# Top-1 experts without hidden-row transposes, fetched first matrices, gathered residual rows, earlier fetches at block ends

### Which function is being tuned?

```python
def _L2_attn_ref(x, Wq, bq, Wk, bk, Wv, bv):          # H = 256
    ...
    attn = jnp.einsum('blh,bmh->blm', q / hidden, k)
    attn = jnp.where(eye[None, :, :], mask_value, attn)
    attn = jax.nn.softmax(attn, axis=-1)
    return jnp.einsum('blm,bmh->blh', attn, v)

def _L2_ffn_ref(hidden_states, Wr, br, W1, W2):       # H, FFN, E = 256, 1024, 8
    x = hidden_states.reshape(-1, h)
    route = jax.nn.sigmoid(x @ Wr + br)
    max_prob = jnp.max(route, axis=1, keepdims=True)
    max_ind = jnp.argmax(route, axis=1)
    for e in range(n_experts):
        mask = (max_ind == e)[:, None].astype(x.dtype)
        y = jax.nn.gelu(x @ W1[e], approximate=False) @ W2[e]
        out = out + mask * y
    out = out * max_prob
    ...

def _L3_attn_ref(x, Wq, Wk, Wv, Wo, q_phase_angle, alibi_log_slopes):
    # 16 heads of 64, 4 key/value heads, q rotated by a phase, causal scores with a slope
    ...

def _L3_ffn_ref(x, W_sw, b_sw, W1, b1, W2, b2):       # E = 8, capacity 333 rows each
    ...
    buf = buf.at[routes, pos_safe].set(xs)
    h = _gelu(jnp.einsum('ecd,edf->ecf', buf, W1) + b1[:, None, :])
    expert_out = jnp.einsum('ecf,efd->ecd', h, W2) + b2[:, None, :]
    gathered = expert_out[routes, jnp.minimum(pos_tok, capacity - 1)]
    final = jnp.where(keep[:, None], gathered, xs)
    ...
```

### Which lines change?

The expert class keeps all second matrices, but has three buffers for first matrices; each tile's first matrix is fetched by its expert number, the first two before the masked attention ends. The first product has the matrix as its weights and the turned rows as its columns, so that its result has the hidden units on the partitions; GELU writes it straight into what the second product reads, and the eight transposes and their copies are gone. Rows scattered for the capacity experts are 257 instead of 513 numbers wide; the residual rows are written to `h1_scratch` after each batch and gathered by GpSimd. In the masked attention two routing pieces stand one place later and a wait is left to the first batch. At the ends of three blocks SyncE issues the first transfers of the next block.

```diff
+    def load_rows(self, nc, eng, s, buf, landed):
+        at = nc.sync.value_load(self.tile_row[0:1, s:s + 1], min_val=0, max_val=E * REGION)
+        eng.dma_start(buf[:, :], self.xs[bass.ds(at, 128), :]).then_inc(landed, 16)
+
+    def load_attention(self, eng):
+        for half in range(2):
+            eng.dma_start(self.ang[:, half, :], self.ins["l_ang"].partition_broadcast(128)).then_inc(self.ang_in, 16)
+        eng.dma_start(self.slope[:, :], self.ins["l_slope"].partition_broadcast(TT)).then_inc(self.slope_in, 16)
+        eng.dma_start(self.wq_in[:, :, :, :], self.ins["l_wq"].rearrange("p (h d r) -> p h d r", h=H3, r=2)
+                      ).then_inc(self.wq_landed, 16)
+        eng.dma_start(self.wk[:, :], self.ins["l_wk"]).then_inc(self.kv_in, 16)
+        eng.dma_start(self.wv[:, :], self.ins["l_wv"]).then_inc(self.kv_in, 16)
+
+    def load_sequence(self, eng, b):
+        send_rows(eng, self.xn[:, :, :], self.ys[bass.ds(b * T, T), D:2 * D].rearrange("(t p) c -> p t c", p=TT), self.xn_in)
...
-        EVERY = [("x", 0), ("x", 1), ("q", 0), ("rx", 0), ("q", 1), ("rx", 1), ("k", 0), ("k", 1)]
+        EVERY = [("x", 0), ("x", 1), ("q", 0), ("q", 1), ("rx", 0), ("k", 0), ("rx", 1), ("k", 1)]
...
+            sync.wait_ge(tiles_ready, 1)
+            for s in range(2):
+                e = nc.sync.value_load(routed.tile_expert[0:1, s:s + 1], min_val=0, max_val=E - 1)
+                experts.load_first(sync, ins["moe1"], e, s)
             sync.wait_ge(h_sent, 32 * B)
             for p in range(2):
                 sync.wait_ge(scattered[p], 8 * NT * B)
+            for s in range(2):
+                routed.load_rows(nc, sync, s, routed.first_rows[s], routed.first_in[s])
...
                 pe.wait_ge(piece_out, base(b))
-                pe.wait_ge(v_out, base_v(b))
                 if first:
+                    pe.wait_ge(v_out, base_v(b))
                     pe.wait_ge(route_consts, 1)
                     pe.wait_ge(wr_in, 32)
                 scores(0)
@@ -2087,15 +2125,15 @@
                 scores(2)
                 some_piece("q", 0)
                 turn(1)
-                some_piece("rx", 0)
                 product(0)
                 some_piece("q", 1)
+                some_piece("rx", 0)
+                some_piece("k", 0)
                 some_piece("rx", 1)
-                some_piece("k", 0)
                 turn(2)
                 product(1)
+                some_piece("k", 1)
                 some_piece("rl", 0)
-                some_piece("k", 1)
...
+    FIRST = KT * 1024
+    SECOND = 8 * D
...
+        self.w2 = nc.alloc_sbuf_tensor_at("expert_w2", [128, E, self.SECOND], F32, offset=end - 4 * E * self.SECOND)
+        self.w1 = nc.alloc_sbuf_tensor_at("expert_w1", [128, 3, self.FIRST], F32, offset=self.at)
         self.loaded = ctx.enter_context(nc.semaphore("experts_loaded"))
+        self.w1_in = [ctx.enter_context(nc.semaphore(f"expert_w1_in{i}")) for i in range(3)]
...
+            eng.dma_start(self.w2[:, e, :], src[e][:, self.FIRST:]).then_inc(self.loaded, 16)
...
+    def load_first(self, eng, src, e, s):
+        eng.dma_start(self.w1[:, s % 3, :], src[bass.ds(e, 1), :, 0:self.FIRST].rearrange("e p n -> (e p) n")
+                      ).then_inc(self.w1_in[s % 3], 16)
...
+                if s >= 2:
+                    e = nc.sync.value_load(routed.tile_expert[0:1, s:s + 1], min_val=0, max_val=E - 1)
+                    if s >= 3:
+                        sync.wait_ge(h_done, 2 * (s - 3) + 2)
+                    experts.load_first(sync, ins["moe1"], e, s)
                 if s >= 4:
                     sync.wait_ge(y_out, s - 3)
-                sync.dma_start(xb[s % 4][:, :], routed.xs[bass.ds(at, 128), :]).then_inc(x_in[s % 4], 16)
+                if s >= 2:
+                    routed.load_rows(nc, sync, s, xb[s % 4], x_in[s % 4])
+                if s == 4:
+                    routed.load_attention(sync)
+            for p in range(2):
+                sync.wait_ge(y_sent[p], 16 * (NS // 2))
+            routed.load_sequence(sync, 0)
...
-                    sc.activation(hg[s % 2][:, 512 * q:512 * q + 512], psH[s % 2][q][:, :], ACT.Gelu).then_inc(g_ready, 1)
+                    sc.activation(hT[s % 2][:, 4 * q:4 * q + 4, :], psH[s % 2][q][:, :].rearrange("p (c q) -> p c q", c=4),
+                                  ACT.Gelu).then_inc(g_ready, 1)
 
             for s in range(NS):
...
                 r.then_inc(x_turned, 1)
 
             def first(s):
-                e = expert(s)
                 pe.wait_ge(xT_ready, s + 1)
+                pe.wait_ge(experts.w1_in[s % 3], 16 * (s // 3 + 1))
                 for q in range(2):
                     if s >= 2:
                         pe.wait_ge(g_ready, 2 * s - 3 + q)
-                    for k in range(KT):
-                        r = mm(psH[s % 2][q][:, :], xT[s % 2][:, k, :],
-                               experts.w[:, e, 1024 * k + 512 * q:1024 * k + 512 * q + 512],
-                               start=k == 0, stop=k == KT - 1)
+                    for c in range(4 * q, 4 * q + 4):
+                        at = 128 * (c % 4)
+                        for k in range(KT):
+                            r = mm(psH[s % 2][q][:, at:at + 128], experts.w1[:, s % 3, FF * k + 128 * c:FF * k + 128 * c + 128],
+                                   xT[s % 2][:, k, :], start=k == 0, stop=k == KT - 1, skip_group_check=True)
                     r.then_inc(h_done, 1)
-
-            def hidden_turn(s):
-                for q in range(2):
-                    pe.wait_ge(g_ready, 2 * s + q + 1)
-                    if s >= 1:
-                        pe.wait_ge(gT_ready, 2 * s - 1 + q)
-                    for c in range(4 * q, 4 * q + 4):
-                        r = nc.tensor.transpose(psG[q][:, 128 * (c % 4):128 * (c % 4) + 128],
-                                                hg[s % 2][:, 128 * c:128 * c + 128], sh.ident[:, :])
-                    r.then_inc(g_turned, 1)
 
             def second(s):
                 e = expert(s)
@@ -2317,9 +2345,8 @@
                     pe.wait_ge(y_out, s)
                 for c in range(8):
                     if c % 4 == 0:
-                        pe.wait_ge(gT_ready, 2 * s + c // 4 + 1)
-                    at = KT * FF + D * c
-                    r = mm(psY[:, 0:D], hT[s % 2][:, c, :], experts.w[:, e, at:at + D], start=c == 0, stop=c == 7)
+                        pe.wait_ge(g_ready, 2 * s + c // 4 + 1)
+                    r = mm(psY[:, 0:D], hT[s % 2][:, c, :], experts.w2[:, e, D * c:D * c + D], start=c == 0, stop=c == 7)
                 r.then_inc(y_done, 1)
 
             turn(0)
@@ -2329,12 +2356,9 @@
             for s in range(NS):
                 if s + 1 < NS:
                     first(s + 1)
-                hidden_turn(s)
                 if s + 2 < NS:
                     turn(s + 2)
-                if s >= 1:
-                    second(s - 1)
-            second(NS - 1)
+                second(s)
 
 
...
-ROW = 2 * D + 1
+ROW = D + 1
...
+            def keep_h(b):
+                sync.wait_ge(h_done, b + 1)
+                send_rows(sync, routed.h[bass.ds(b * T, T), :].rearrange("(t p) c -> p t c", p=TT),
+                          sh.h[:, bass.ds(NT * b, NT), :], h_kept)
+
             def body(b, p, first, last):
                 if later(b):
                     fetch(b + 2, N0 + 2 if first else 22 * b + 10)
                 if not first:
+                    keep_h(b - 1)
                     send_plain(b - 1)
             batches(sync, body)
+            keep_h(B - 1)
             send_plain(B - 1)
+            sync.wait_ge(h_kept, 32 * B)
             sync.wait_ge(plain_sent, 32 * B)
             sync.wait_ge(scattered, 16 * NT * B)
+            sync.wait_ge(consts, 1)
+            send_rows(sync, routed.cap_rows, xs[0:CAP, :].rearrange("(t p) c -> p t c", p=TT), routed.cap_in)
...
-                g.tensor_copy(row[:, :, D:2 * D], sh.h[:, bass.ds(3 * b, 3), :])
...
+                def fetch(e, p):
+                    pool.wait_ge(to_ready, e + 1)
+                    pool.sem_inc(fetch_begun, 1)
+                    for t in range(NT):
+                        nc.gpsimd.indirect_dma_start(
+                            out=hb[p][:, t, :], out_offset=None, in_=routed.h[:, :],
+                            in_offset=bass.IndirectOffsetOnAxis(to[p][:, t:t + 1], 0), bounds_check=B * T - 1,
+                            oob_is_err=False).then_inc(hb_in[p], 16)
+
+                for i in range(2):
+                    r = nc.gpsimd.memset(hb[i][:, :, :], 0.0)
+                r.then_inc(hb_clear, 1)
+                pool.wait_ge(hb_clear, 1)
+                fetch(0, 0)
+
                 def body(e, p, i, has_next):
+                    if has_next:
+                        fetch(e + 1, 1 - p)
...
+                        target(1 - p, i + p)
+                    dve.wait_ge(hb_in[p], 16 * NT * (i + 1))
```

(101 more changed lines are left out.)

30 lines of the change are left out of this document (6 added, 24 removed).

### What does the profiler show before the change?

The page is one execution under the profiler, slowest core; times in us unless marked ns, Lnnn a source line. Parts: engine busy times, 40 slices in busy tenths (PEclk is TensorE's granted clock), DMA queues, the critical chain, the costliest instruction groups (busy, mean ns, idle before and its releaser), DMA issues. The chain is left out here.

```text
span 2095.9 us, 32369 instructions
## 1 busy us (share of the span) xinstructions
PE 1792.9 (86%) x9586; PEld 1187.0 (57%) x9586; DVE 1117.2 (53%) x3612; ACT 754.5 (36%) x1859; POOL 522.2 (25%) x710
## 2 busy tenths in 40 slices
PE   3599999987987899788876999779889998884998
PEld 3344444435665677655653767546566666663766
DVE  6477676764245766735552434366666666651111
ACT  1144444442321154322211111066556666631221
POOL 0211000003001122301122333333454445441112
PEclk9899999998997999999987999979999999996999
DMA  5645454509600000081111121070100010003351
GB/s 186 145 95 100 76 101 77 96 1 320 280 0 0 1 1 1 1 328 27 27 35 43 57 65 55 25 186 8 27 21 14 20 28 21 21 20 97 117 168 45
DMA packets 82954, 153.90 MB, mean 73 GB/s; under 512 B 24613, under 2 KB 66484, under 8 KB 78862
## 3 DMA queue, kind: packets, MB, share of 16 engines
q1 hardware_dynamic: 61337, 131.24, 22.8%
q0 software_dynamic: 19712, 18.79, 3.5%
q10 hardware_dynamic: 1764, 2.23, 0.5%
HBM read 90.78 MB, written 64.62 MB: 74 GB/s over the span
## 5 line engine op out<-in xcount | busy, mean ns | idle before, releaser
L2536 POOL TENSOR_SCALAR l_P<-l_P,l_ri 111x111 f32<-111x111 f32 (+1 forms) x256 | 178.0, 714 | 185.9 <-DVE l_ri L2711 185.6
L790 ACT ACTIVATE PT<-psT 111x666 f32<-111x666 f32 x192 | 139.4, 726 | 163.4 <-PE psT L888 163.1
L2796 ACT ACTIVATE l_P<-l_S,l_nm 111x111 f32<-111x111 f32 (+2 forms) x384 | 179.3, 471 | 27.1 <-DVE l_nm L2704 26.9
L687 DVE TENSOR_REDUCE mx<-psS 111x2 f32<-111x666 f32 x192 | 159.6, 847 | 28.0 <-PE psS L873 28.0
L899 PE MATMUL psO<-PT,vS 111*32 111x333 f32 x768 | 147.3, 462 | 0.1
L2954 PE MATMUL l_psP<-ident,l_P 111*111 111x111 f32 x768 | 104.3, 273 | 32.1 <-DVE l_PT L2720 26.0
L2954 PEld LDWEIGHTS l_psP<-ident,l_P 111*111 111x111 f32 x768 | 91.5, 182 | 63.2 <-issue 34.8
L2704 DVE CUSTOM_DVE_ANT_0 l_S<-l_psA,l_am 111x111 f32<-111x111 f32 (+1 forms) x256 | 79.1, 330 | 76.2 <-PE l_psA L2940 68.4
L2299 PE MATMUL t_psH<-expert_w,t_xT 128*128 x224 | 103.1, 605 | 1.5 <-DVE t_xT L2233 1.2
L2322 PE MATMUL t_psY<-expert_w,t_hT 128*128 x448 | 101.7, 380 | 0.7 <-DVE t_yb L2249 0.7
L2177 ACT ACTIVATE t_hg<-t_psH 128x512 f32<-128x512 f32 x56 | 33.5, 598 | 186.6 <-PE t_psH L2299 186.6
(11 more groups left out here) (468 smaller groups left out, 3807.2 us busy)
## 6 DMA issues: line engine op xcount, KB each, us to landing
xs_scratch<-zeros SPq DMA_DIRECT2D x30, 896.0 KB, 24.2
expert_w<-in_moe_dram SPq DMA_DIRECT2D x8, 2048.0 KB, 25.5
c_w<-in_moe_dram SPq DMA_DIRECT2D x16, 1024.0 KB, 7.6
qs<-halves_scratch SPq DMA_DIRECT2D x128, 83.5 KB, 3.3
ks<-halves_scratch SPq DMA_DIRECT2D x112, 83.5 KB, 4.1
halves_scratch<-high SPq DMA_DIRECT2D x32, 167.0 KB, 3.2
halves_scratch<-low SPq DMA_DIRECT2D x32, 167.0 KB, 4.1
c_xb<-xs_scratch SPq DMA_DIRECT2D x8, 577.1 KB, 7.3
```

The costliest lines, as they stand in the source:

```text
L687: v.tensor_reduce(mx[J % 2][:, t, c:c + 65:64], psS[s % 2][0:TT, :, 0:T], AX.X, ALU.max, negate=True).then_inc(max_done, 1)
L790: s_.activation(PT[jp % 2][:, :, a, :], psT[0:TT, :, 0:T], ACT.Exp).then_inc(exp_done, 1)
L2536: r = g.tensor_scalar(Pt, Pt, ri[:, c % 2, 2 * t + half:2 * t + half + 1], None, ALU.mult)
L2796: s_.activation(P[c % 4][:, half, at(t):at(t + 1)], Sm[:, half, at(t):at(t + 1)], ACT.Exp, bias=nm[:, c % 2, i:i + 1], scale=-1.0, accum_o ...
```

### How fast was the old version?

| what | value |
|---|---|
| time, median of three | 2106.49 us |
| the profiled execution's own time | 2097.64 us |
| its span | 2095.9 us |
| TensorE (PE) busy | 1792.9 us, 86% |
| VectorE (DVE) busy | 1117.2 us, 53% |
| ScalarE (ACT) busy | 754.5 us, 36% |
| GpSimd (POOL) busy | 522.2 us, 25% |
| mean granted TensorE clock | 0.94 of full speed |
| first top-1 product, L2299 | 224 records, 103.1 us busy |
| second top-1 product, L2322 | 448 records, 101.7 us busy |
| 1 MB expert matrices in the last block, issue to landing | 7.6 us median |

### What was predicted before the run?

The prediction took TensorE to bound the top-1 expert stage and VectorE's chain to limit the masked attention's gain. It summed 16 + 5 + 14.5, about 36 us, to 2070 us, with a range of 2052 to 2087 us.

### Faster or slower?

New time over old: 0.9823, so faster.

| | before | after |
|---|---|---|
| time, median | 2106.22 us (4 runs, 2099.73 to 2106.55) | 2067.66 us (4 runs, 2064.75 to 2071.71) |
| ratio, with its 95% interval | | 0.9823 [0.9804, 0.9842] |
| profiled execution's own time | 2097.64 us | 2068.74 us |

The kernel became 38.6 us faster. The two profiled spans differ by only 28.9 us: the profiled execution of before happened to be 8.6 us shorter than the median, in work ahead of the change (its masked attention begins at 895.5 us, in all the other traces of this study at 899.4 to 904.3). So stages are compared here, not spans.

What follows compares the result with a forecast made beforehand.

Steps and rivals of the forecast that it cites:

- the sum: Whole kernel: 16 us top-1 experts, 5 us masked attention and 14.5 us block ends, about 36 us less.
- What a record costs: Top-1 first product: load and 128 columns overlap, about 0.11 us a record, 3.5 to 4.2 us for 32.
- The rival: Top-1 first product: loads do not hide, 0.22 us a record, kernel near 2156 us; chance of slower 0.07.
- The fetched matrices: Top-1 experts: 1 MB per tile, asked for two tiles ahead, landing in 7.6 us, should stay hidden.
- The top-1 term: Top-1 experts: a tile falls from about 8.0 to 7.4 us, some 16 us over 28 tiles.
- The masked attention: Later place of routing pieces hides part of TensorE's 1.01 us wait for routing rows; 5 us over seven batches.
- The first block end: Before the top-1 experts: transfers issued ahead of the block end save about 2.5 us of 15.04 us idle.
- The second block end: Before the attention with slopes: earlier transfers and earlier VectorE constants save 5 us of 13.99 us idle.
- The third block end: Before the capacity experts: earlier transfers and rows half as long save 7 us of 23.33 us idle.
- Gathered residual rows: Capacity experts: the gathered rows come many microseconds before VectorE needs them; no time counted.

### Why was the prediction right in size, and where its steps failed?

The forecast was 2070 us, 36 us faster; the kernel took 2067.66 us, 38.6 us faster, ratio 0.9823 [0.9804, 0.9842]. The terms behind the sum fit less well than the sum, and that the sum came so close is partly luck.

**The main cause: the top-1 experts' first product with the matrix as weights, without the eight transposes.** By the traces it is worth 24 of the 38.6 us. With the old product put back in the changed kernel the stage took 230.3 us, as in the kernel before (230.4), and the kernel 2092.91 us, ratio 0.9955; with the new product alone in the kernel before, the stage took 206.4 us, as in the changed kernel (206.3), and the kernel 2082.31 us, ratio 0.9889.

**What a record costs: right.** The forecast took a load and 128 columns to overlap, about 0.11 us a record and 3.5 to 4.2 us for the 32 records of a first product, from rows of transposes and of weight loads. They took 3.73 us, 0.111 us apart, and TensorE was busy for all of a stretch of 25 tiles. The Trainium skill says under "TensorE: Matmul & The Clock Gate", section "Step-by-step: what each phase is for", that the next weights are loaded while the running matmul streams, through a read port of their own. The trace agrees: 896 loads of 194 ns each stand beside 896 records 111 ns apart, and no idle time is put down to the records. The rival, loads that do not hide (0.22 us a record, 2156 us), did not come about. The fetched matrices stayed hidden, as forecast: they land in 5.2 us (median), and a tile takes over 7.

**The top-1 term was mis-sized: 16 us forecast, 24 measured.** The forecast took a tile to fall from 8.0 to 7.4 us, which puts the first product in the middle of its 3.5 to 4.2 us. With 3.73 us the tile came to 7.245 us (25 tiles took 181.12 us, and 199.89 before), so that 28 tiles give 21 us. The other 3 us lie at the ends of the stage, which the forecast did not count. Two of them are at its start: before, TensorE waited 1.21 us for turned rows ahead of the third first product, which is gone, and the two first products ahead of it took 9.35 us at a mean granted clock of 0.74, now 8.58 us at 0.82.

**The masked attention: the step failed.** The forecast took the 1 us wait for the routing rows, seen in one batch, as time to be had, and counted 5 us over seven batches. The stage became 4.2 us longer (218.8 against 214.6), with TensorE's busy time all but the same (170.4 and 170.0 us). The waits before the routing rows and the scores fell by 18.7 us (14.1 to 4.0, 9.2 to 0.6), the wait for the probabilities rose by 17.0 (3.9 to 20.9), and two smaller ones rose by 5.4 (0.6 to 4.4 before the projections, 4.7 to 6.3 before the values). The reason read from this is that TensorE waits on VectorE's and ScalarE's chain, which runs from the routing over the scores to the exponentials: ahead of a batch's first exponential ScalarE still waits some 10 us for VectorE (9.99 and 10.20 us in one batch of each kernel). From one batch's first scatter to the next it takes, up to the sixth batch, 24.5 to 25.5 us in the old order and 24.2 to 26.7 in the new. With the old order put back in the changed kernel the stage took 214.6 us again and the waits came back, at 2064.41 us, ratio 0.981 [0.9786, 0.9834], so within the intervals the whole kernel does not tell the orders apart. Over all traces the three with the old order show 214.6 to 216.8 us, the five with the new one 215.7 to 219.0. That the new order gains nothing is shown; whether it costs some 3 us, and why, is open.

**The first block end: the step failed.** From the last scatter's issue to the first turned rows of the top-1 experts the forecast was 2.5 us less, measured were 1.6 more (9.1 to 10.7 us). The early row fetch gains 0.7 us (11.4 us when the rows are fetched at the start of the next block), but the two 1 MB matrices, now fetched here, run beside the last scattered rows: the row fetch starts 8.2 us after the last scatter's issue, and 5.9 us when the matrices are asked for behind the rows (the last scatter then lands in 4.8 us, and not in 7.4). In the kernel with the new product alone, which also asks for these matrices early, this block end took 12.1 us. Asking for them behind the rows made the kernel no faster, 2069.98 us: SyncE then held the block's end up with issuing, and the first product waited 1.41 us for its matrix. The price is that of fetching at this place at all.

**The second block end: right in mechanism.** To the first turned probabilities of the attention with slopes the forecast was 5 us less, measured 3.8, nearly all from the earlier transfers: with the rows and the constants fetched at the next block's start again it took 40.3 us, as before (40.2), instead of 36.4. What the rows and what the constants bring was not taken apart.

**The third block end: right in size, mostly for the lesser of the two reasons that the forecast gave.** Up to the first turned rows of the capacity experts the forecast was 7 us for the early fetch and the shorter rows together, measured 7.5. With rows of 513 numbers again and the early fetch kept it took 15.3 us, with narrow rows and the fetch at the start of the next block 9.5, with both changes 9.1, before 16.6. The narrow rows bring 6.2 us: the scatter lands in 4.3 instead of 6.1 us (median), so the fetch starts sooner, and the fetch lands sooner too.

**Gathered residual rows: right.** The 24 gathers cost 1.44 us each on GpSimd, and the last stage took 181 us before and after.

**What the sum left out:** the attention with slopes became 8.2 us shorter in the two traces compared. The kernels with rows of 513 numbers took 507.0 to 508.6 us there, those with 257 numbers 499.2 to 503.8; with the wide rows put back in the changed kernel it took 507.0 instead of 500.4. So the forecast missed 8 us in the top-1 stage and 8 us here, and counted 5 us in the masked attention and 2.5 at the first block end that turned into losses of 4.2 and 1.6. The errors nearly cancelled.

### What carries over to other kernels?

When a product's result has to be transposed for the next product, exchange weights and columns so that it comes out turned: here four times as many records with 128 columns each cost 3.73 us against 3.60 and saved transposes of 1.04 us per tile, on an engine without a gap. A wait that ends on another engine's chain moves when instructions are reordered; price the reordering by that chain, not by the wait. Ahead of a block end, ask what the wait ends on: at the last one here, narrowing the scattered rows brought 6.2 us and moving the fetch 0.4, while at the one before it the moved transfers brought 3.9. Keep large transfers in mind that run beside it.

### What did the runs show of the hardware that was not expected?

VectorE stood still for longer while wider rows were being scattered, although it has no part in the scatter. In the second round of the attention's loop VectorE stands still for 5.30, 5.10 and 5.25 us in the three kernels with wide rows and for 2.78 to 2.92 us in the five with narrow rows, each time with no releaser in the profile ("issue"), while scattered rows are in flight. The third scatter of that batch lands 10.0 to 10.2 us after its issue with wide rows and 4.9 to 5.1 us with narrow ones. The batch around it takes 66.1 to 66.2 us in the wide kernels and 61.9 in four of the five narrow ones. In the fifth, the one with the old top-1 product, it takes 66.3 us, and there TensorE too stands at "issue" for 2.43 us just after VectorE's stall. With wide rows put back the whole stage took 507.0 against 500.4 us, and 4.3 of these 6.6 us lie in this batch. That the stall goes with the width of the rows is shown by eight traces, though the kernels with wide rows differ in GpSimd's copy of the residual too; its mechanism is only argued. The DMA view of these few microseconds has two packets of an instruction queue among those of the scatter (542 packets with wide rows, 338 with narrow ones), which would fit an instruction fetch that stands behind the scatter's packets.

The Trainium skill says under "Runtime: NRT & Kernel Launch", section "Instruction fetch mechanics", that each sequencer fetches its instructions through a DMA queue, and that a taken branch to a place outside the pages held waits for such a fetch. The place of the stall agrees with that: the loop has two rounds and so jumps back once, and the stall stands at VectorE's first operation after the jump, 5.25 us with wide rows put back and 2.86 us in the changed kernel. But no run here took the scatter away from the branch.
